# FFN2 with token-major output: activation tiles stationary, ternary w2 streamed

### Which function is being tuned?

```python
def bitlinear158(x, w, b):
    xq = act_quant(rms_norm(x))      # rounded to -128..127 per token
    wq = weight_quant(w)             # rounded to -1, 0, 1, times mean |w|
    return jnp.einsum('bsd,od->bso', xq, wq) + b
...
h = jax.nn.silu(bitlinear158(x, w1, b1))
h = jax.nn.gelu(h, approximate=False)
h = layer_norm(h, ln_g, ln_b)
return bitlinear158(h, w2, b2)
...
xn = _layernorm(x, axis=-1)
s = _L0_attn_ref(xn, L0_attn_W_in, L0_attn_W_out)
g = _silu(_L0_ffn_ref(xn, ...))
x = x + s * g
```

### What does the change do?

The scratch layout of w2 becomes four blocks of 512 features with 1 KB pieces per row in place of sixteen of 128 with 256 B. A 128 x 128 tile of activations is the stationary side and 512 columns of w2 are the moving side, so the result has tokens on the partitions. For each quarter and block of 512 features, four PSUM banks collect the four token tiles while w2 goes by in eight pieces of 1 MB, four buffers deep; the eight banks alternate between two such groups. There are two x2q buffers, loaded in eight pieces of 1 MB each, those of the next quarter between the w2 pieces of the current one. Scale and bias are one VectorE instruction with the bias replicated over the partitions, the gate product and the sum follow per 128 x 512 unit, with x and s loaded through ScalarE's queue and y stored in units of 256 KB.

```diff
@@ -58,7 +58,7 @@
-    w2t_sc = scr("w2t_sc", [ND, NOC, 128, 128], BF16)
+    w2t_sc = scr("w2t_sc", [4, 128, NOC, 512], BF16)
@@ -188,22 +187,16 @@
     pg.close()
 
     pm = ExitStack()
-    x2q = sb(pm, "x2q", [128, NOC * 512], BF16)
-    w2b = [sb(pm, f"w2b{j}", [128, NOC * 128], BF16) for j in range(2)]
-    c2bc = sb(pm, "c2bc", [128, 512], F32)
-    c2r = sb(pm, "c2r", [1, 128], F32)
-    b2row = sb(pm, "b2row_t", [1, D], F32)
+
+    x2q = [sb(pm, f"x2q{j}", [128, NOC * 512], BF16) for j in range(2)]
+    w2b = [sb(pm, f"w2b{j}", [128, 8 * 512], BF16) for j in range(4)]
+    b2bc = sb(pm, "b2bc", [128, D], F32)
     mtmp = [sb(pm, f"mtmp{j}", [128, 512], F32) for j in range(2)]
-    gb_ = [sb(pm, f"gb_{j}", [128, 512], BF16) for j in range(2)]
-    gq = sb(pm, "gq", [128, 4 * D], BF16)
-    xcb = sb(pm, "xcb", [128, D], F32)
-    scb2 = sb(pm, "scb2", [128, D], BF16)
-    sg32 = sb(pm, "sg32", [128, D], F32)
-    ocb = sb(pm, "ocb", [128, D], F32)
-    pM = [pst(pm, f"pM{j}", [128, 512], F32) for j in range(2)]
-    pTg = [pst(pm, f"pTg{j}", [128, 512], BF16) for j in range(2)]
-    pCt = pst(pm, "pCt", [1, 128], F32)
-    pCb = pst(pm, "pCb", [128, 128], F32)
+    gb_ = [sb(pm, f"gb_{j}", [128, 512], F32) for j in range(2)]
+    xcb = [sb(pm, f"xcb{j}", [128, 512], F32) for j in range(2)]
+    scb2 = [sb(pm, f"scb2{j}", [128, 512], BF16) for j in range(2)]
+    ocb = [sb(pm, f"ocb{j}", [128, 512], F32) for j in range(2)]
+    pM = [pst(pm, f"pM{j}", [128, 512], F32) for j in range(8)]
     pm.close()
@@ ... @@
-            g.dma_start(out=w2t_sc[:, c, :, :].rearrange(
-                            "dpc o dp -> o dpc dp"),
-                        in_=tb[:, 0:F].rearrange("o (dpc dp) -> o dpc dp",
-                                                 dpc=ND)
+            g.dma_start(out=w2t_sc[:, :, c, :].rearrange("b o dp -> o b dp"),
+                        in_=tb[:, 0:F].rearrange("o (b dp) -> o b dp", b=4)
@@ ... @@
     def M_sync(s):
-        s.dma_start(out=b2row[0:1, :], in_=b2_h[0:1, :]
+        def xload(q, p):
+            if q >= 2:
+
+                s.wait_ge(S("m_pc"), 32 * (q - 1))
+            s.dma_start(out=x2q[q % 2][:, p * 4096:(p + 1) * 4096].rearrange(
+                            "p (oc t) -> p oc t", oc=8),
+                        in_=xq2_sc[p * 8:(p + 1) * 8, :,
+                                   q * 512:(q + 1) * 512]
+                        .rearrange("oc o t -> o oc t")
+                        ).then_inc(S(f"m_x{p}"), 16)
+
+        def wload(n):
+            if n >= 4:
+                s.wait_ge(S("m_pc"), n - 3)
+            b, p = (n // 8) % 4, n % 8
+            s.dma_start(out=w2b[n % 4][:].rearrange("p (oc dp) -> p oc dp",
+                                                    oc=8),
+                        in_=w2t_sc[b, :, p * 8:(p + 1) * 8, :]
+                        ).then_inc(S(f"m_w{n % 4}"), 16)
+
+        for p in range(4):
+            xload(0, p)
+            wload(p)
+        for p in range(4, 8):
+            xload(0, p)
+        for n in range(4, 128):
+            q, r = n // 32, n % 32
+            if q < 3 and r >= 6 and r % 3 == 0 and r < 28:
+                xload(q + 1, r // 3 - 2)
+            wload(n)
+
+    def M_pe(t):
+        for n in range(128):
+            a, p = n // 8, n % 8
+            quar, dpb = a // 4, a % 4
+            if dpb == 0:
+                t.wait_ge(S(f"m_x{p}"), 16 * (quar + 1))
+            t.wait_ge(S(f"m_w{n % 4}"), 16 * (n // 4 + 1))
+            for j in range(4):
+                u = a * 4 + j
+                if p == 0 and u >= 8:
+                    t.wait_ge(S("m_ev"), u - 7)
+                for k in range(8):
+                    oc = p * 8 + k
+                    ins = t.matmul(pM[u % 8][:],
+                                   x2q[quar % 2][:, oc * 512 + j * 128:
+                                                 oc * 512 + (j + 1) * 128],
+                                   w2b[n % 4][:, k * 512:(k + 1) * 512],
+                                   start=(oc == 0), stop=(oc == NOC - 1))
+                if p == 7 and j < 3:
+                    ins.then_inc(S("m_mm"), 1)
+            ins.then_inc(S("m_pc"), 1)
+
+
+    def m_unit(u):
+        return (u // 16) * 4 + u % 4, (u // 4) % 4
+
+    def M_vec(v):
+        v.wait_ge(S("m_b2"), 16)
+        for u in range(64):
+            qt, b = m_unit(u)
+            if u % 4 < 3:
+                v.wait_ge(S("m_mm"), 3 * (u // 4) + u % 4 + 1)
+            else:
+                v.wait_ge(S("m_pc"), 8 * (u // 4 + 1))
+            if u >= 2:
+                v.wait_ge(S("m_sil"), u - 1)
+            v.scalar_tensor_tensor(mtmp[u % 2][:], pM[u % 8][:],
+                                   c2c[:, qt:qt + 1],
+                                   b2bc[:, b * 512:(b + 1) * 512],
+                                   ALU.mult, ALU.add).then_inc(S("m_ev"), 1)
+            v.wait_ge(S("m_sil"), u + 1)
+            v.wait_ge(S(f"m_xs{u % 2}"), 32 * (u // 2 + 1))
+            v.tensor_mul(gb_[u % 2][:], gb_[u % 2][:], scb2[u % 2][:])
+            v.drain()
+            if u >= 2:
+                v.wait_ge(S(f"m_y{u % 2}"), 16 * (u // 2))
+            v.tensor_add(ocb[u % 2][:], xcb[u % 2][:],
+                         gb_[u % 2][:]).then_inc(S("m_comb"), 1)
+
+    def M_act(s):
+        def xs(u):
+            qt, b = m_unit(u)
+            s.dma_start(out=xcb[u % 2][:],
+                        in_=x_h[qt * 128:(qt + 1) * 128,
+                                b * 512:(b + 1) * 512]
+                        ).then_inc(S(f"m_xs{u % 2}"), 16)
+            s.dma_start(out=scb2[u % 2][:],
+                        in_=s_sc[qt, :, b * 512:(b + 1) * 512]
+                        ).then_inc(S(f"m_xs{u % 2}"), 16)
+
+        s.dma_start(out=b2bc[:], in_=b2_h[0, :].partition_broadcast(128)
                     ).then_inc(S("m_b2"), 16)
...
+        xs(0)
+        xs(1)
+        for u in range(64):
+            s.wait_ge(S("m_ev"), u + 1)
+            if u >= 2:
+
+                s.wait_ge(S("m_comb"), u - 1)
+                xs(u)
+            s.activation(gb_[u % 2][:], mtmp[u % 2][:],
+                         AF.Silu).then_inc(S("m_sil"), 1)
 
     def M_pool(g):
+        for u in range(64):
+            qt, b = m_unit(u)
+            g.wait_ge(S("m_comb"), u + 1)
+            g.dma_start(out=y_h[qt * 128:(qt + 1) * 128,
+                                b * 512:(b + 1) * 512],
+                        in_=ocb[u % 2][:]).then_inc(S(f"m_y{u % 2}"), 16)
+        for j in range(2):
+            g.wait_ge(S(f"m_y{j}"), 16 * 32)
 
     with nc.Block() as block:
         @block.sync
```

More of the change, by code:

```diff
@@ L92, in build_nc @@
     wsc = sb(ctx, "wsc", [128, 8], F32)
-    b2cols = sb(ctx, "b2cols", [128, ND], F32)
     srow = sb(ctx, "srow_w", [1, 96], F32)
@@ L1108, in M_sync @@
     def M_sync(s):
-        s.dma_start(out=b2row[0:1, :], in_=b2_h[0:1, :]
-                    ).then_inc(S("m_b2"), 16)
[L1111 to L1225, removed]
-    def M_pool(g):
[L1228 to L1232, removed]
+        def xload(q, p):
[7 more added lines that the diff above has]
+                        ).then_inc(S(f"m_x{p}"), 16)
```

### What does the profiler show before the change?

The page is one execution under the profiler, slowest core; times in us unless marked ns, Lnnn a source line. Parts: engine busy times, 40 slices in busy tenths (PEclk is TensorE's granted clock), DMA queues, the critical chain, the costliest instruction groups (busy, mean ns, idle before and its releaser), DMA issues.

```text
span 7871.3 us, 51076 instructions; the slowest of 8 cores (7807.8 to 7871.3 us)
## 1 busy us (share of the span) xinstructions
PE 4131.7 (52%) x18347; PEld 1819.9 (23%) x18688; DVE 2400.3 (30%) x2458; ACT 1604.5 (20%) x1427; POOL 1043.7 (13%) x590
## 2 busy tenths in 40 slices
PE   1157555523337777888576299600000013865957
PEld 1123222201112222333232144200000002432423
DVE  5614333465441001444454200122223321111011
ACT  1100000022225665111111300033333331000000
POOL 0000000001110000111222000034443331000000
PEclk9998777766669998899888699655555556987978
DMA  2211222365671001666687721022222224677666
GB/s 81 59 51 40 69 69 69 87 266 196 206 232 34 23 22 38 210 215 211 185 243 235 246 67 57 35 84 65 64 64 64 64 66 113 141 182 181 146 176 149
DMA packets 380349, 945.67 MB, mean 120 GB/s; under 512 B 49860, under 2 KB 279364, under 8 KB 347076
## 3 DMA queue, kind: packets, MB, share of 16 engines
q1 hardware_dynamic: 315528, 707.47, 31.1%
q0 software_dynamic: 64576, 234.92, 9.7%
HBM read 707.44 MB, written 234.88 MB: 120 GB/s over the span
## 4 chain that ended last, share of the span: by engine, by line
PE 44%; DMA 17%; DVE 15%; ACT 8%; issue 4%; POOLq 4%; POOL 4%; ACTq 2%; DVEq 1%; SPq 1%; another core or an unknown queue 1%
PE pM L1172 11%; PE pF L832 7%; PE pO L925 6%; DMA wstg<-wkvq 4%; POOLq L1095 4%; POOL ab L1096 4%; DMA w1b<-w1t_sc 3%; PE pAV L718 3%; PE pA L629 3%; PE pB L629 3%; PE pZ L724 3%; DMA w2t_sc<-tern 2%; DMA qbuf<-q_sc 2%; PE pS L703 2%; DVE tern L456 2%
## 5 line engine op out<-in xcount | busy, mean ns | idle before, releaser
L832 PE MATMUL pF<-w1b,xq1b 128*128 128x512 bf16 x4014 | 912.5, 388 | 302.3 <-DMA w1b<-w1t_sc 263.7
L1172 PE MATMUL pM<-x2q,w2b 128*128 128x512 bf16 x4008 | 895.5, 382 | 103.0 <-DMA w2b<-w2t_sc 98.3
L986 PE MATMUL pT<-identb,xqt 128*128 128x128 bf16 x1024 | 128.9, 298 | 1365.5 <-DVE xqt L1045 1336.8
L762 ACT ACTIVATE Pp<-pS 128x1024 bf16<-128x1024 f32 x544 | 549.5, 1021 | 896.1 <-DVE pS L741 448.3
L718 PE MATMUL pAV<-Pp,v_km 128*128 128x512 bf16 x1067 | 355.8, 416 | 479.3 <-ACT Pp L762 330.6
L832 PEld LDWEIGHTS pF<-w1b,xq1b 128*128 128x128 bf16 x4096 | 405.6, 99 | 810.3 <-issue 348.5
L1172 PEld LDWEIGHTS pM<-x2q,w2b 128*128 128x128 bf16 x4096 | 399.3, 98 | 575.4 <-issue 110.2
L925 PE MATMUL pO<-woutb,abuf 128*128 128x512 bf16 x2007 | 442.6, 381 | 155.5 <-DMA abuf<-at_sc 153.2
L703 PE MATMUL pS<-qbuf,k_fm 128*128 128x512 bf16 x1061 | 349.0, 422 | 235.1 <-DMA qbuf<-q_sc 233.4
L986 PEld LDWEIGHTS pT<-identb,xqt 128*128 128x128 bf16 x1024 | 89.1, 127 | 1406.6 <-issue 1398.0
L629 PE MATMUL pA<-xn_fm,wres 128*128 128x512 bf16 x1004 | 232.5, 388 | 309.4 <-ACT wres L615 308.4
(11 more groups left out here) (164 smaller groups left out, 4215.0 us busy)
## 6 DMA issues: line engine op xcount, KB each, us to landing
wch<-w1T SPq DMA_DIRECT2D x32, 4096.0 KB, 16.0
wch<-w2T SPq DMA_DIRECT2D x128, 1024.0 KB, 6.6
h_sc<-hsil POOLq DMA_DIRECT2D x256, 256.0 KB, 4.7
hbF<-h_sc SPq DMA_DIRECT2D x16, 4096.0 KB, 14.1
wstg<-wkvq SPq DMA_DIRECT2D x96, 512.0 KB, 3.8
w1t_sc<-tern POOLq DMA_DIRECT2D x16, 2048.0 KB, 24.5
w1b<-w1t_sc SPq DMA_DIRECT2D x16, 2048.0 KB, 16.2
w2t_sc<-tern POOLq DMA_DIRECT2D x64, 512.0 KB, 9.3
```

What stands on the lines that cost most here:

```text
L762: s.activation(Pp[g % 2][:], pS[g % 2][:], AF.Exp, scale=SC_ATT).then_inc(S("f_exp"), 1)
L832: ins = t.matmul(pF[u % 2][:], xq1b[:, dc * T + qt * 128: dc * T + (qt + 1) * 128], w1b[ob % 2][:, dc * 512:(dc + 1) * 512], start=(dc == ...
L1172: ins = t.matmul(pM[w % 2][:], w2b[w % 2][:, oc * 128:(oc + 1) * 128], x2q[:, oc * 512:(oc + 1) * 512], start=(oc == 0), stop=(oc == NOC - 1))
```

### How fast was the old version?

| what | value |
|---|---|
| time, median of 3 runs | 7911.17 us (7875.19 to 7968.62) |
| the profiled execution | 7872.83 us, span 7871.3 us |
| TensorE busy, matmuls | 4131.7 us (52% of the span) |
| VectorE busy | 2400.3 us (30%) |
| ScalarE busy | 1604.5 us (20%) |
| FFN2's matmuls (L1172) | 895.5 us busy, 103.0 us idle just before them |
| FFN2's share of the chain that ended last (L1172) | 11% |
| store of rounded w2 (w2t_sc, 64 of 512 KB) | median 9.3 us to landing; 2% of the chain |
| load of w1 tiles in FFN1 (16 of 2048 KB) | median 16.2 us to landing; 3% of the chain |

### What did the forecast say?

FFN2 was taken as bounded by TensorE, with waits at its seams; 10 + 896 + 26 + 20 + 30 = 982 us, 291 less, plus 20 from FFN1, takes 7911 to 7600 us, range 7500 to 7710.

### Faster or slower?

New time over old: 0.9595, so faster.

The changed kernel takes 7576.53 us, the median of 3 runs (7569.95 to 7675.12), where the kernel before took 7911.17. The ratio to the kernel before is 0.9595, with a 95% interval of 0.9499 to 0.969: 4% faster. The profiled execution took 7569.95 us; the spans of its cores lie between 7487.6 and 7568.4 us.

The account below looks back on a forecast made before the run.

Parts of the forecast that it names:

- the seam: End of a quarter in FFN2: combining, x2q load and first w2 tile come one after another; TensorE busy 20 of 100 us.
- The start of the stage: FFN2's start: 10 us to the first matmul; first panel's 16.8 MB takes 82 us at 204 GB/s, adding 26 us.
- The tail: End of FFN2 after the last matmuls: four pieces take about 20 us, where 59 us followed before.
- Stalls: FFN2's transfers: 210 MB in 950 us needs 220 GB/s; larger w2 pieces should help, 30 us allowed for stalls.
- The strongest counter-case of the prediction: FFN2 transfer: eight cores together get only 155 GB/s, 210 MB take 1355 us, time 7993 us; slower by over 1%: 0.02.
- The store of w2: FFN1: storing w2 in 1 KB pieces, where it took 9.3 us at 256 B, may give 20 us more.
- The 311 us of gain: Whole kernel: FFN2's stage 291 us less, 982 from 1273 us, and 20 us more from FFN1; 7911 becomes 7600 us.

### Why was the prediction right?

The prediction was 7600 us in a range of 7500 to 7710; measured were 7576.53 us. The main cause of the gain is that TensorE no longer stands still between the quarters of FFN2. Its 4096 matmuls spanned 1176.2 us on core 0 and span 892.9 us now, which is 283.3 of the 351.1 us that this core gained.

**What a seam was made of.** The prediction read the seam as three things one after the other: combining, the load of the activations, the first w2 tile. That was right. Combining is the last step of a quarter, in which its four token tiles are multiplied with s and added to x. The old seam on core 0 was 90 us: 40 us in which the load was not even issued, because it stood in the queue behind the loads of x and s that waited for the combining, and 50 us of loading. With the new FFN2 but the activations loaded only after the quarter, in pieces of 1 MB, the span was 965.5 to 987.1 us, a seam of 24 to 31 us. With TensorE also made to wait for all 8 MB, each seam was a wait of 47 to 49 us on core 4, and its matmuls spanned 26 us a seam more than with the pieces. So of about 90 us, some 40 went with the combining and the order of the queue, 26 (18 to 28, by core) with starting on the first pieces, and 24 to 31 with the prefetch. The three old seams of core 0 were 90.3, 89.6 and 88.8 us, 268.7 in all. The other 14.6 of the 283.3 us lie inside the quarters, where the transposes that the new orientation leaves out pushed the matmuls back by 0.22 us in each of 64 blocks, 14 us.

**Prefetch alone would not have done it.** With a second activation buffer put into the old orientation, and x and s loaded through another queue, the kernel came to 0.9913 of the time before, 28 us less a seam. TensorE then waited 51 us for a scale row that VectorE copied only after the four combinings. In the new orientation the scale is one value per partition and needs no row, and each 128 x 512 unit is combined by itself while the other four PSUM banks fill. The 84.6 us that prefetch gave there and the 189 to 207 us that the changed FFN2 gave without it (cores 0 and 4) add up to 274 to 291 us, where both together gave 283. The larger is the one that needs no second activation buffer. That the two add up is in part chance: in the old form the prefetch took off only what the loading had beyond the four combinings and the scale row, 90 - 62 = 28 us, in the new one all that was left of a seam. No run parts the new orientation from the unit-by-unit combining that comes with it, so which of them removes how much of the 40 us stays open.

**The start of the stage.** Forecast were 10 us to the first matmul and 82 us for the first panel, the 256 matmuls of the first block of 512 features: 56 us of matmuls and 26 because its 16.8 MB would be loaded at 204 GB/s. On core 0 the first matmul starts 18 us after the first load is issued (6546.0 us) and the panel ends at 6628.5, after 64.5 us with a single wait of 5.2 us. That is 82.5 us where 92 were forecast, 8 us too little for the first matmul and 18 too much for the panel. The 204 GB/s were too low for what a core can get: they are the rate of the 8 MB load by itself, while tiles of w2 are loaded beside it. The kernel before moved 315 GB/s over 40 us of that load (core 0; stretch, busy times, clock, queue share, GB/s), and the changed one 291 GB/s at 0.93 of the queues between 6558 and 6658 us.

```profile
6872.00:6912.00 40.00, 4.80 (x14) 2.32 (x14) 6.78 (x10) 0.00 (x0) 0.53 (x1) 0.50 1.01 315
```

**The tail.** Forecast were 20 us; it is 30.7 on core 0. The last four units go one by one, as the timeline shows (start, duration):

```profile
7458.12 0.74 DVE L1169 SCALAR_TENSOR_TENSOR mtmp<-pM,c2c,b2bc 128x512 f32<-128x512 f32 x1
7459.36 0.46 ACTq L1189 DMA_DIRECT2D scb<-s_sc  x1
7463.05 0.69 DVE L1175 TENSOR_TENSOR gb<-gb,scb 128x512 f32<-128x512 f32 x1 [4.19 <-DMA scb<-s_sc]
7464.49 0.74 DVE L1169 SCALAR_TENSOR_TENSOR mtmp<-pM,c2c,b2bc 128x512 f32<-128x512 f32 x1
```

In ScalarE's program the loads of x and s for a unit stand behind the wait for that same unit's evacuation (L1169), and VectorE evacuates the next unit only after it has combined this one. So each unit waits for its own loads: in the chain the last four loads of s take 3.1 to 4.7 us each, and a store follows. The buffers are free earlier: those of the unit evacuated at 7464.49 were free at 7458.2, when the unit two before it was combined. Loads issued ahead of the wait for the evacuation are the next thing to try; no run here did.

**Stalls.** 30 us were allowed for stalls on transfers; behind that one wait core 0 has none. In its windows of 100 us between 6700 and 7400 us it moves 196 to 253 GB/s, 233 at a queue share of 0.75 in one of them, where the old tiles gave 150 at 0.71. Per busy share that is 233 / 0.75 = 311 GB/s against 150 / 0.71 = 211 GB/s, and the pieces of w2 are 8 KB long in place of 256 B. The Trainium skill, DMA: Bandwidth & Descriptors, section Specifications, puts the smallest transfer at line rate at 512 B; these two rates agree with it. They do not show it alone, since the streams beside w2 differ too, and with pieces still of 256 B but cut out of the new layout's longer rows the old FFN2 moved 147 GB/s at 0.83, 177 per busy share (core 4, 6600 to 6700 us). The strongest counter-case of the prediction, that eight cores together get only the 155 GB/s of before, so that the stage takes 1355 us, did not come about. It had taken the rate that the old kernel asked for as one that the cores could get: the old stage was bounded by TensorE in these stretches, 99.5% busy with the queues at 0.71 to 0.73.

**The store of w2.** 20 us less in FFN1 were forecast from shorter pieces being slow; core 0 shows 17.2 us. The kernel before with the new layout alone had FFN1's matmuls in 1170 to 1175 us on four cores, against 1188.8 to 1209.4 on the eight cores before, while its whole time did not differ measurably (0.9985, interval 0.9957 to 1.0014). Over all profiles the median is 1193 us with the old layout (16 cores) and 1175 with the new one in the new FFN2's kernels (24 cores). The mechanism was right and small.

**What was not in the sum.** The slowest core, 5, ran its matmuls in 965.9 us in place of 893, at a granted clock of 0.81 for part of the stage. These 73 us need not be the change's doing: in the profile of the old kernel with only the new layout, cores 0 and 1 showed the same 0.81, and took 1280 and 1285 us for an FFN2 that took their neighbours 2 and 3 1173 and 1168. On core 0 the stage took 7487.6 - 6546.0 = 941.6 us where 982 were forecast: 30 us for stalls, 10 at the start and 12 in the matmuls behind the first panel (828 in place of 840) too much, 11 us in the tail too little. The cores 0 to 3 ended between 7487.6 and 7519.8 us. So 7600 lies close to 7576.53 in part by luck: the slower clock of two cores filled what had been allowed for stalls. The 311 us of gain were also worked out from an execution of 7872.83 us and taken from the median, 7911, which is 38 us higher.

### What carries over to other kernels?

When an engine stands still between two blocks of work, write down in order what is issued in the gap, not only what ends it: here the wait named a w2 load, while 40 of 90 us were a load held back in its queue behind loads that waited for another engine. A second buffer pays only for the part that is loading; look first whether the next block also waits for the last one's epilogue through a small value, and choose an orientation in which scale and bias need no transposing and the epilogue goes unit by unit. And if loading cannot be moved ahead, cutting it into pieces that the engine can start on gives about half of what prefetch and pieces give together (26 of some 50 us a seam here).

### What did the runs show of the hardware?

**A third clock.** Beside full clock (1.00, 2.4 GHz) and half (0.50, 1.2 GHz, on core 5 from 6564 to 6574 us, ahead of the stage's first matmul) there is a steady 0.81: all of the 2 us windows from 6660 to 6676 us on core 5 of the changed kernel show it, while TensorE did nothing but matmuls of 512 columns, as on the other cores. The Trainium skill, TensorE: Matmul & The Clock Gate, section Seeing it yourself, describes a limit on peak current that takes a whole die to 13/16 of the clock, 81.2%, once three of its cores run dense matmuls. The number agrees. That it takes the whole die, and that it comes whenever three cores are dense, does not agree with this trace: cores 4 and 5 were held at 0.81 in windows in which cores 6 and 7 of the same die had 1.00, and on the other die four cores ran FFN2 for 800 us at 1.00. In the old kernel with only the new layout of w2 it was two cores of a die as well: the cores 0 and 1 had 0.81 between 6700 and 6900 us, while the cores 2 and 3 had 1.00 from 6800 us on. What sets it off stays open here.

**Rates.** With loads of 1 MB in pieces of 1 KB and 8 KB side by side, eight cores at work, one core moved 291 GB/s over 100 us and up to 329 GB/s over 40 us (6575 to 6615 us on core 5, queues fully busy). The old kernel, with pieces of 1 KB and 256 B, reached 315 GB/s over 40 us between two quarters (6872 to 6912 us on core 0), although the 8 MB load by itself, 8.4 MB in 41.1 us, suggests 204: the rate of one load is not that of the core when others run beside it.
